# Rotary scores of long row blocks as pairs of 64-row matmuls

### Which function is being tuned?

```python
scores = jnp.einsum('bhsr,btr->bhst', q_lat, c_kv) + jnp.einsum('bhsd,btd->bhst', q_rope, k_rope[:, 0])
scores = scores / jnp.sqrt(jnp.float32(DN + DR))
scores = jnp.where(causal, scores, jnp.finfo(scores.dtype).min)
probs = jax.nn.softmax(scores, axis=-1)
out_lat = jnp.einsum('bhst,btr->bhsr', probs, c_kv)
out = jnp.einsum('bhsr,hdr->bhsd', out_lat, wuv)
s = out.transpose(0, 2, 1, 3).reshape(b, s, H * DV) @ w_out
g = silu(xn @ dequantised.T + bias)
return x + s * g
```

### What does the change do?

The rotary keys lie in the first half of `krT` twice, on partitions 0 to 63 and again on 64 to 127; the second half keeps them with zeros above for the banks that stay as they were. Rotary queries are written twice too, so that each head and row block has 128 transposed partitions that hold its 64 dimensions twice. `qr_row` becomes one buffer of 1024 columns where there were two of 512. In a slot with i >= 3 all plain matmuls come first (with the rotary one of an odd last bank), then pairs of rotary matmuls: the even bank over partitions 0 to 63, the odd one over 64 to 127. Slots with i < 3 keep the padded form.

```diff
-        qr = [at(f"qr{k}", [128, NT], BF16, ...) for k in range(2)]
-        qr_row = [at(f"qr_row{k}", [128, 512], BF16, ...) for k in range(2)]
+        qr = [at(f"qr{k}", [128, 2 * NT], BF16, ...) for k in range(2)]
+        qr_row = at("qr_row", [128, 1024], BF16, R5 + 48 * KB)
...
-                ve.tensor_tensor(kr_pad[t % 2][:, 64:96], kr_a[:, 0:32], kr_b[:, 32:64], ALU.subtract
+                twice = kr_pad[t % 2][:, 0:128].rearrange("p (e n) -> p e n", e=2)
+                ve.tensor_tensor(twice[:, :, 0:32], kr_a[:, 0:32].unsqueeze(1).broadcast_to([128, 2, 32]),
+                                 kr_b[:, 32:64].unsqueeze(1).broadcast_to([128, 2, 32]), ALU.subtract
...
-                pe.transpose(ps_tr[:, 512:640], kr_pad[t % 2][:, 64:192], ident[:])
-                pe.transpose(ps_tr[:, 640:768], kr_pad[t % 2][:, 0:128], ident[:]).then_inc(a_tr, 1)
+                pe.transpose(ps_tr[:, 512:640], kr_pad[t % 2][:, 0:128], ident[:])
+                pe.transpose(ps_tr[:, 640:768], kr_pad[t % 2][:, 64:192], ident[:]).then_inc(a_tr, 1)
...
-                rope = krT[:, (h % 2) * SEQ:(h % 2) * SEQ + SEQ]
-                q_r = qr[(h // 2) % 2][:, p * 128:p * 128 + 128]
+                q_r = qr[(h // 2) % 2][:, p * 256 + (h % 2) * 128:p * 256 + (h % 2) * 128 + 128]
...
+                pairs = nb // 2 if i >= 3 else 0
                 for b in range(nb):
                     if p == 0 and b == 3 and s >= 1:
                         pe.wait_ge(s_exp, s)
-                    pe.matmul(out, q_n, kk, start=True, stop=False)
-                    pe.matmul(out, q_r, rr, start=False, stop=True).then_inc(s_mm, 1)
+                    pe.matmul(out_of(b), q_n, columns(keys[:], b), start=True, stop=False)
+                    if b >= 2 * pairs:
+                        pe.matmul(out_of(b), q_r, columns(krT[:, SEQ:2 * SEQ], b), start=False, stop=True
+                                  ).then_inc(s_mm, 1)
+                for c in range(pairs):
+                    for e in range(2):
+                        pe.matmul(out_of(2 * c + e), q_r[64 * e:64 * e + 64, :],
+                                  columns(krT[64 * e:64 * e + 64, 0:SEQ], 2 * c + e), start=False, stop=True
+                                  ).then_inc(s_mm, 1)
...
-                if n >= 2:
-                    ve.wait_ge(qr_ld[n % 2], 16 * (n // 2))
+                if n >= 1:
+                    ve.wait_ge(qr_ld[(n - 1) % 2], 16 * ((n + 1) // 2))
...
-                ve.tensor_tensor(o[:, :, 0, :], a[:, :, 0, :], b[:, :, 1, :], ALU.subtract
+                ve.tensor_tensor(o[:, :, :, 0, :], twice(a[:, :, 0, :]), twice(b[:, :, 1, :]), ALU.subtract
...
-                ve.wait_ge(s_mm, banks_done(s) + 1)
+                ve.wait_ge(s_mm, banks_done(s) + (2 if i in (4, 5) else 1))
...
-                    out=qr[(n // 2) % 2][:, 512 * k:512 * k + 512].rearrange("p (t n) -> p t n", t=4),
-                    in_=qr_row[k][:]).then_inc(qr_ld[k], 16)
+                    out=qr[(n // 2) % 2][:, 1024 * k:1024 * k + 1024].rearrange("p (t n) -> p t n", t=8),
+                    in_=qr_row[:]).then_inc(qr_ld[k], 16)
```

More of the change, by code:

```diff
@@ L215, in build_nc @@
         qn = [at(f"qn{k}", [128, NT], BF16, R5 + 24 * KB + 2 * KB * k) for k in range(2)]
[L216 to L221, removed]
+        qr = [at(f"qr{k}", [128, 2 * NT], BF16, R5 + 28 * KB + 4 * KB * k) for k in range(2)]
+        v = [at(f"v{k}", [128, SEQ], BF16, R5 + 36 * KB + 4 * KB * k) for k in range(2)]
+        qr_a = at("qr_a", [128, 512], F32, R5 + 44 * KB)
+        qr_b = at("qr_b", [128, 512], F32, R5 + 46 * KB)
+        qr_row = at("qr_row", [128, 1024], BF16, R5 + 48 * KB)
+        o_row = [at(f"o_row{k}", [128, 512], BF16, R5 + 50 * KB + KB * k) for k in range(2)]
         P, PT = [], []
@@ L500, in rotary_row @@
                 ve.wait_ge(a_prod, 2 * (t + 1))
-                ve.tensor_tensor(kr_pad[t % 2][:, 64:96], kr_a[:, 0:32], kr_b[:, 32:64], ALU.subtract
+                twice = kr_pad[t % 2][:, 0:128].rearrange("p (e n) -> p e n", e=2)
+                ve.tensor_tensor(twice[:, :, 0:32], kr_a[:, 0:32].unsqueeze(1).broadcast_to([128, 2, 32]),
+                                 kr_b[:, 32:64].unsqueeze(1).broadcast_to([128, 2, 32]), ALU.subtract
                                  ).then_inc(a_rope, 1)
-                ve.tensor_tensor(kr_pad[t % 2][:, 96:128], kr_a[:, 32:64], kr_b[:, 0:32], ALU.add
+                ve.tensor_tensor(twice[:, :, 32:64], kr_a[:, 32:64].unsqueeze(1).broadcast_to([128, 2, 32]),
+                                 kr_b[:, 0:32].unsqueeze(1).broadcast_to([128, 2, 32]), ALU.add
                                  ).then_inc(a_rope, 1)
@@ L693, in scores, with out_of, columns @@
                 keys = kn[h % 2]
-                rope = krT[:, (h % 2) * SEQ:(h % 2) * SEQ + SEQ]
                 q_n = qn[h % 2][:, p * 128:p * 128 + 128]
-                q_r = qr[(h // 2) % 2][:, p * 128:p * 128 + 128]
+                q_r = qr[(h // 2) % 2][:, p * 256 + (h % 2) * 128:p * 256 + (h % 2) * 128 + 128]
+                def out_of(b):
+                    if b == 0 and i > 0:
+                        return bank(fb).rearrange("p (c n) -> p c n", c=2)
+                    return bank(fb + b)[:, 0:min(512, 256 * (i + 1) - 512 * b)]
+                def columns(t, b):
+                    if b == 0 and i > 0:
+                        return t.rearrange("p (c n) -> p c n", n=256)[:, 0:i + 1:i, :]
+                    if b == 0:
+                        return t[:, 0:256]
+                    return t[:, (4 * b - 2) * 128:min((4 * b + 2) * 128, 2 * i * 128)]
+                pairs = nb // 2 if i >= 3 else 0
                 for b in range(nb):
@@ L817, in rotate, with twice @@
                 ve.wait_ge(pj_cp[k], g // 2 + 1)
-                if n >= 2:
-                    ve.wait_ge(qr_ld[n % 2], 16 * (n // 2))
+                if n >= 1:
+                    ve.wait_ge(qr_ld[(n - 1) % 2], 16 * ((n + 1) // 2))
                 a = qr_a[:].rearrange("p (t a n) -> p t a n", t=8, a=2)
                 b = qr_b[:].rearrange("p (t a n) -> p t a n", t=8, a=2)
-                o = qr_row[n % 2][:].rearrange("p (t a n) -> p t a n", t=8, a=2)
-                ve.tensor_tensor(o[:, :, 0, :], a[:, :, 0, :], b[:, :, 1, :], ALU.subtract
+                o = qr_row[:].rearrange("p (t e a n) -> p t e a n", t=8, e=2, a=2)
+                def twice(x):
+                    return x.unsqueeze(2).broadcast_to([128, 8, 2, 32])
+                ve.tensor_tensor(o[:, :, :, 0, :], twice(a[:, :, 0, :]), twice(b[:, :, 1, :]), ALU.subtract
                                  ).then_inc(r_out, 1)
-                ve.tensor_tensor(o[:, :, 1, :], a[:, :, 1, :], b[:, :, 0, :], ALU.add
+                ve.tensor_tensor(o[:, :, :, 1, :], twice(a[:, :, 1, :]), twice(b[:, :, 0, :]), ALU.add
                                  ).then_inc(r_out, 1)
```

### What does the profiler show before the change?

One profiled execution on the slowest core, in us unless ns is written; L12 is line 12 of the kernel. 1 busy time (PEld: TensorE's weight loads), 2 busy tenths in 40 slices (PEclk: granted clock), 3 DMA queues, 4 the chain that ended last, 5 costly groups with the idle time before them and its releaser, 6 DMA issues.

```text
span 2242.4 us, 48934 instructions; the slowest of 8 cores (2231.2 to 2242.4 us)
## 1 busy us (share of the span) xinstructions
PE 2102.5 (94%) x19040; PEld 1596.6 (71%) x19040; DVE 1094.6 (49%) x2288; ACT 691.8 (31%) x1099; POOL 82.2 (4%) x134
## 2 busy tenths in 40 slices
PE   0999999899999999999999577999999999999998
PEld 0887444566666666666666366888888888888887
DVE  2884000466666666666666434444444444444442
ACT  1564001455555555555555300000000000000000
POOL 0000000000000000000000000000000000000000
PEclk9999999999999999999999789999999999999999
DMA  9867542699999988988987999999999999999992
GB/s 205 274 222 195 108 77 40 82 136 138 138 137 134 139 134 136 137 131 133 138 129 119 189 196 232 193 186 186 189 191 192 183 184 187 186 191 191 192 188 53
DMA packets 613281, 358.06 MB, mean 160 GB/s; under 512 B 497088, under 2 KB 567104, under 8 KB 606272
## 3 DMA queue, kind: packets, MB, share of 16 engines
q1 hardware_dynamic: 535232, 243.25, 58.3%
q0 software_dynamic: 43008, 78.13, 24.9%
q10 hardware_dynamic: 34816, 33.56, 5.1%
HBM read 286.17 MB, written 25.17 MB: 139 GB/s over the span
## 4 chain that ended last, share of the span: by engine, by line
PE 90%; SPq 4%; DMA 3%; issue 1%; DVE 1%; ACT 0%; POOL 0%; DVEq 0%; ACTq 0%; POOLq 0%
PE ps_all L1081 19%; PE ps_all L1060 19%; PE ps_all L595 7%; PE ps_all L649 7%; PE ps_all L711 6%; PE ps_all L725 6%; PE ps_all L712 5%; PE ps_all L669 5%; PE ps_all L658 5%; PE ps_all L681 4%; PE ps_ka L557 3%; PE ps_kb L559 3%; SPq L971 2%; PE ps_x L543 1%; DMA xa<-x_ln 1%
## 5 line engine op out<-in xcount | busy, mean ns | idle before, releaser
L1081 PE MATMUL ps_all<-wg_r,xnT 128*128 128x256 bf16 x4096 | 454.3, 274 | 27.4 <-DMA wg_r<-w_nat 11.0
L1081 PEld LDWEIGHTS ps_all<-wg_r,xnT 128*128 128x128 bf16 x4096 | 401.6, 98 | 80.1 <-issue 31.9
L1060 PE MATMUL ps_all<-wo_r,oT 128*128 128x256 bf16 x4032 | 442.7, 273 | 7.3 <-PE ps_all L1081 7.3
L1144 DVE TENSOR_SCALAR w_nat<-q_st,scz 128x128 bf16<-128x128 int32 x1024 | 267.6, 346 | 368.1 <-DMA wg_r<-w_nat 368.1
L1060 PEld LDWEIGHTS ps_all<-wo_r,oT 128*128 128x128 bf16 x4032 | 393.5, 98 | 56.4 <-issue 11.1
L907 ACT ACTIVATE P<-ps_all,negm 128x2048 bf16<-128x2048 f32 (+7 forms) x256 | 312.8, 1223 | 250.6 <-DVE negm L838 250.6
L838 DVE TENSOR_REDUCE negm<-ps_all 128x1 f32<-128x2048 f32 (+7 forms) x256 | 347.7, 1358 | 82.7 <-PE ps_all L712 65.9
L711 PE MATMUL ps_all<-kn,qn 128*128 128x512 bf16 (+1 forms) x640 | 230.4, 360 | 18.6 <-DMA qr<-qr_row 7.9
L712 PE MATMUL ps_all<-krT,qr 128*128 128x512 bf16 (+1 forms) x640 | 225.6, 360 | 0.0
L835 DVE TENSOR_TENSOR ps_all<-ps_all,mask_sb 128x256 f32<-128x256 f32 x256 | 110.2, 431 | 188.9 <-PE ps_all L712 185.7
L725 PE MATMUL ps_all<-v,PT 128*128 128x128 bf16 x2304 | 173.1, 221 | 23.2 <-DMA PT<-P 23.2
(11 more groups left out here) (64 smaller groups left out, 1487.8 us busy)
## 6 DMA issues: line engine op xcount, KB each, us to landing
q_st<-q_t SPq DMA_DIRECT2D x64, 1024.0 KB, 10.2
xa<-x_ln SPq DMA_DIRECT2D x32, 1024.0 KB, 7.4
wo_r<-wout_t POOLq DMA_DIRECT2D x64, 512.0 KB, 11.7
wh<-wh_t POOLq DMA_DIRECT2D x32, 640.0 KB, 9.1
x_t<-x_ln ACTq DMA_DIRECT2D x64, 256.0 KB, 4.5
out_own<-x_t ACTq DMA_DIRECT2D x64, 256.0 KB, 3.6
wqd_bf<-wqd_t POOLq DMA_DIRECT2D x12, 1024.0 KB, 8.7
xnT<-xn_scr SPq DMA_DIRECT2D x4, 2048.0 KB, 21.7
```

What stands on the lines that cost most here:

```text
L1060: mm = pe.matmul(bank(rt // 2)[:, (rt % 2) * 256:(rt % 2) * 256 + 256], oT[:, K * NT + rt * 128:K * NT + rt * 128 + 128], wo_r[b % 4][:, k ...
L1081: mm = pe.matmul(bank(4 + rt // 2)[:, (rt % 2) * 256:(rt % 2) * 256 + 256], xnT[:, K * NT + rt * 128:K * NT + rt * 128 + 128], wg_r[b % 4] ...
L1144: op = ve.tensor_scalar(out=w_nat[b % 2][:, w:w + 128], in0=q_st[b % 2][:, w:w + 128], scalar1=scz[oc % 2][:, col:col + 1], scalar2=scz[oc ...
```

### How fast was the old version?

| what | value |
|---|---|
| time, median of 3 runs | 2240.67 us (2239.55 to 2241.15) |
| the profiled execution's own time | 2243.96 us |
| its span on the slowest core | 2242.4 us |
| spans of the 8 cores | 2231.2 to 2242.4 us |
| TensorE matmul busy | 2102.5 us (94% of the span) |
| VectorE, ScalarE busy | 1094.6 us (49%), 691.8 us (31%) |
| plain scores, L711 | 640 matmuls, 230.4 us busy |
| rotary scores, L712 | 640 matmuls, 225.6 us busy |
| attention stage, first to last rotary score | 396.6 to 1275.2 us |

### Did it help?

New time over old: 1.0141, so slower.

The changed kernel takes 2272.63 us where the kernel before takes 2240.53 us in the same comparison: a ratio of 1.0141 (95% interval 1.0121 to 1.0161), 32 us slower. Some executions of these kernels ran with one die at a lower granted clock; only the others are compared, and where too few of those remain for an interval, the text gives their times as they are and, of one trace, reads only the die that kept its clock.

A forecast was written before the change was run, and what follows sets the result against it. The prediction took TensorE to bound the attention stage: 2241 us before, less 44 for pairs, plus 19 for array shape changes and 3 for waiting on transposes, gave 2219 us, range 2194 to 2250.

The forecast's parts named there:

- TensorE bounds the stage, at full clock.: Attention stage: TensorE is busy for 199 of 200 us at 2.4 GHz and waits for nothing; columns streamed count.
- Seven pairs of a head run side by side and save 1.39 us.: Rotary matmuls: 14 of a head's 20 read 64 rows each, in pairs; over 32 heads this saves 44 us.
- A change of shape costs 0.06 us, 19 us in all.: Score slots: switching the array from 128 rows to 64 and back, twice in 160 slots, estimated at 0.06 us each.
- The mask addition starts later ... nothing is lost there.: Score slots: the mask waits for all first halves, but a slot's scores end sooner, so no loss was counted.
- The queries' second copy costs only DMA time.: Rotary queries: transposing them twice adds 512 columns a head on 10752, 5% more transposing; no VectorE cost was counted.
- Waiting for transposes costs 3 us, through DMA load.: Attention stage: DMA engines at a share of 0.90 to 0.95 get more transposing; 3 us of waiting added.
- The strongest way to the other side, 2283 us by 0.27 us for each change of shape.: Score slots: each change empties the array and exposes a weight load, 86 us against 44; chance of slower 0.23.

### Why was the prediction wrong?

Forecast were 2219 us, from 2194 to 2250, and a faster kernel; measured were 2272.6 us, 32 us slower than before. (A slot is the score matmuls of one row block i of one head.) The main cause of the loss is two stalls of TensorE in nearly every head, one new (0.76 us) and one grown from 0.28 to 0.83 us, both for ScalarE's exponentials: its waits for them rose from 4, of 6.3 us in all, to 63, of 43.5 us. One comes from the order of the matmuls and the other from VectorE writing the rotary queries twice; the forecast put the cost of both at nothing. With the order alone changed the kernel took 2259.9 us, 20 us more than before, and with the doubled queries alone 2257.7 (one execution), 18 more. Putting the changed kernel's matmuls back to 128 rows in their new places showed that the pairs give 6 us back, and 20 and 18 less 6 is the loss of 32. With both causes taken out of the changed kernel (the slots of i = 7 in their old form, the second copy of the queries not written) it took 2241.8 us, the time of before.

- *TensorE bounds the stage, at full clock.* True of the kernel before (199 of 200 us busy). But it was bound by a small margin, and the forecast took that state for granted in the kernel after. Before the change the slot of i = 4 already lost 0.28 us to the exponentials of i = 5 (it could start at 807.87 and started at 808.15), hidden in the modelled end of the matmul before it; and the wait in the slot of i = 7 had about 0.25 us to spare (the exponentials were through at 814.69, passing that on takes about 0.1 us, and the matmul started at 815.05).
- *Seven pairs of a head run side by side and save 1.39 us.* True. Two 64-row matmuls of 512 columns took 0.39 us together, the duration of one over 128 rows being 0.38.
- *A change of shape costs 0.06 us, 19 us in all.* Too small. It was 0.10 us on the way in and 0.11 on the way out, about 34 us in 160 slots. So the slots with one pair (i = 3, 4, 5) earn nothing, 0.85 us against 0.86, and TensorE saves 10 us in place of 25. The rule of the Trainium skill, TensorEngine Tiling (Array Packing), Key Properties, that changing the tiling mode drains the engine agrees with this trace in kind: each change costs time, though less than the 0.17 us by which a matmul's duration exceeds its distance to the next. Put back to 128 rows in the same order the kernel took 2278.8 us, so the pairs are worth 6 us, not 10: the change of shape in the slot of i = 3 also delays that slot's exponentials, which free the bank 4.28 us after its start with the pairs and 4.18 without, 3 us in 31 heads.
- *"The mask addition starts later ... nothing is lost there."* This is the step that failed. The change puts all plain matmuls of a slot first, and the forecast looked only at the mask and not at the wait that stands between those matmuls. In the slot of i = 7 the fourth one must wait until the last slot's exponentials leave its bank, and now it is TensorE's fourth matmul there, not its seventh: TensorE gets to the wait 0.65 us sooner. The mask of i = 3 does start later too, 1.02 us after the slot's start where it was 0.70, and its exponentials are through 4.14 us after the start where it was 3.81. The two together, less the 0.25 us that were to spare, make a stall of 0.76 us a head, 24 us in 31 heads; 0.12 us of it is the later mask's part, as that was what was left when only the slots of i = 7 went back to their old form, a kernel that took 2259.0 us.
- *The queries' second copy costs only DMA time.* The forecast left its cost on VectorE out of the sum without a reason, and this failed as well. Two operations of 0.42 us became two of 0.68, and they stand right ahead of the mask and maxima of i = 5, whose exponentials TensorE already waited for: 0.54 us a head, 16 us in 30 heads. With the second copy not written after the first group (part of the scores then uses stale queries) the kernel took 2255.5 us, 17 less. That VectorE is busy for only half of the time didn't help. The Trainium skill, VectorE: DVE Perf Modes, in its section on the TRN2 errata, gives (N + 151) / 0.96 ns for an fp32 addition of two tensors; the trace agrees, with 0.42 us for 256 columns and 0.68 to 0.69 for 512, though the result is written as bf16 here.
- *Waiting for transposes costs 3 us, through DMA load.* The kind is right and the size is small. The probabilities' transposes cost nothing more: TensorE waited 19.2 us for them, where it was 23.2, and the DMA share fell to 0.89 and 0.87. The cost is one wait at the start of the stage, 14.9 us where it was 7.9, for the transpose of the second group of queries. That transpose, twice as large, landed 20.6 us after its issue where it took 13.8; a weight load under way at the same time landed after 20.3 us where it took 13.6. With both causes of the stalls taken out and the doubled transposes still there, the wait was 13.5 us. Whether the size alone or also its place among the other transfers makes the 7 us is not shown.
- *The strongest way to the other side, 2283 us by 0.27 us for each change of shape.* Its time is near by chance. The mechanism isn't there: 0.21 us for a pair of changes, not 0.54, and the kernel gets slower when the pairs are taken away.

The sum by what was measured, each with its count: 24 us (the early wait) and 16 us (VectorE) and 7 us (the start) less 44 and plus 34 for the pairs is 37 us. The stage grew by 34.6 us and the time by 32. The rest of the kernel after the stage was 10 us shorter in the profiled execution of the changed kernel than in that of before, on the slowest core (957 against 968 us). Most of that is one core of one execution: the other seven cores of before have 960 to 965 us there, and the eight of the changed kernel 956 to 963.

### What carries over to other kernels?

An engine that is busy for 199 of 200 us may be within a quarter of a microsecond of waiting for another one. Before counting what a change saves on it, follow each of its waits in the stage: when the thing waited for is ready, and when the engine gets there in the new order, since work moved behind a wait is work that no longer covers it. The busy share of a helper engine says nothing of an operation that stands in its program ahead of the one the bound engine waits for. And a pair of half-row matmuls has to pay for the two changes of shape around it: here one pair of 512 columns just did, so only slots with two pairs gained.

### What did the runs show of the hardware?

Two matmuls of 64 rows each, on different halves of the partitions and into different banks, take together the time of one: 0.39 us for two of 512 columns, 0.60 us for four, where four over 128 rows took 1.02 us. A change from 128-row to 64-row matmuls costs 0.10 us and the way back 0.11 us at full clock. That holds with the weights' loads, which the trace shows starting with the first matmul of the new shape (805.89 for 805.90, and 806.22 for 806.22) and not ahead of it as between matmuls of one shape (805.32 for 805.37):

```profile
805.32 0.15 PEld L720 LDWEIGHTS ps_all<-kn,qn 128*128 128x128 bf16 x2
...
805.89 0.10 PEld L726 LDWEIGHTS ps_all<-krT,qr 64*128 64x128 bf16 x2 [0.42 <-issue]
805.90 0.39 PE L726 MATMUL ps_all<-krT,qr 64*128 64x512 bf16 x2
...
806.22 0.34 PEld L674 LDWEIGHTS ps_all<-wh,c_kvT 128*128 128x128 bf16 x6 [0.23 <-issue]
```
